# A hybrid attention kernel: the constants of its later stages and the second part of its attention weights are loaded at other places in the queue

## The edit

The load of `const` and `w_rest` (event "rest") is issued behind the store of the reciprocals during half 13, chunk 2, in place of half 12, chunk 3. The load of the second part of `w_att` is issued behind the stores of the query parts of unit 2, in place of behind the load of half 2.

```diff
@@ attention_events
         add(2 * b + 3, 4, ("r_load", b))
         add(2 * b + 3, 6, ("scale", b))
         add(2 * b + 4, 2, ("fuse", b))
-    add(HALVES - 4, 3, ("rest",))
+    add(HALVES - 3, 2, ("rest",))
     add(HALVES - 1, 3, ("pack", HALVES - 2))
@@ attention_stage, SyncE
                     else:
                         store_parts(sp, u, k, slice(0, UT), parts_stored)
+                    if (u, k) == (2, "q"):
+                        sp.dma_start(wa[:, first:], dram["w_att"][:, first:]).then_inc(w_out_loaded, 16)
                 elif e[0] == "store":
@@ attention_stage, SyncE, the event "load"
                     for j in range(AJ):
                         sp.dma_start(qbd[u % 2][32 * j:32 * j + n, :, j, cols].bitcast(F32),
                                      queries[j][0:n, :, cols]).then_inc(qk_loaded[v % 4], 16)
-                    if v == 2:
-                        sp.dma_start(wa[:, first:], dram["w_att"][:, first:]).then_inc(w_out_loaded, 16)
                 elif e[0] == "rest":
                     sp.wait_ge(work_mm, filled[("max", HALVES - 2, 1)])
                     sp.dma_start(const[:, P:], dram["const"][:, P:]).then_inc(mem["rest_loaded"], 16)
```

## What the kernel has to compute

```python
def _mha(x, w_in, b_in, w_out, b_out, num_heads):          # 16 heads of 8 features
    qkv = x @ w_in.T + b_in
    q, k, v = jnp.split(qkv, 3, axis=-1)
    ...
    scores = jnp.einsum('...qhd,...khd->...hqk', q, k)
    probs = jax.nn.softmax(scores, axis=-1)
    out = jnp.einsum('...hqk,...khd->...qhd', probs, v).reshape(lead + (L, E))
    return out @ w_out.T + b_out
...
g = _mha(x, w_in_g, b_in_g, w_out_g, b_out_g, NUM_HEADS)   # over all 256 tokens
xb = x.reshape(Bn, sub_num, sub_len, E)                    # windows of 16 tokens
l = _mha(xb, w_in_l, b_in_l, w_out_l, b_out_l, NUM_HEADS).reshape(Bn, Sn, E)
fused = jnp.concatenate([g, l], axis=-1)
return fused @ w_f.T + b_f
...
x = x + _L0_attn_a_ref(_layernorm(x), ...)   # the stage of the change
x = x + _L0_ffn_ref(_layernorm(x), ...)      # first use of the constants of later stages
x = x + _L0_attn_b_ref(_layernorm(x), ...)
x = x + _L0_ffn_ref(_layernorm(x), ...)
```

## The kernel as it stood

| what | value |
|---|---|
| time, median of 3 (lowest to highest) | 457.62 us (452.91 to 458.24) |
| profiled execution: its own time | 460.1 us |
| profiled execution: span of the core | 458.0 us |
| mean granted TensorE clock, share of full speed | 0.967 |
| TensorE matmul busy | 405.9 us, 89% of the span |
| VectorE busy | 280.2 us, 61% |
| ScalarE busy | 248.3 us, 54% |
| GpSimd busy | 112.2 us, 24% |
| transfers by the hardware queue q1 | 45.31 MB, 36.3% of 16 engines |
| second part of the attention weights, size | 576.0 KB, issue to landing 6.5 us |
| constants and weights of the later stages, sizes | 1,040.5 KB, to landing 7.6 us, and 1,271.0 KB, to landing 10.1 us |

### Its profile

One profiled execution on the slowest core, in us unless ns is written; L12 is line 12 of the kernel. 1 busy time (PEld: TensorE's weight loads), 2 busy tenths in 40 slices (PEclk: granted clock), 3 DMA queues, 4 the chain that ended last, 5 costly groups with the idle time before them and its releaser, 6 DMA issues. The chain is left out here.

```text
span 458.0 us, 9242 instructions
## 1 busy us (share of the span) xinstructions
PE 405.9 (89%) x3422; PEld 239.1 (52%) x3422; DVE 280.2 (61%) x699; ACT 248.3 (54%) x495; POOL 112.2 (24%) x152
## 2 busy tenths in 40 slices
PE   5788879899989999899899899879899989779991
PEld 5575446556555655555454633365455546554330
DVE  7857635547737475564605738679447486762866
ACT  6344435757556566657476756676442513234665
POOL 8380502916070340600011000005623102200000
PEclk9999959999999999999889899999999999999997
DMA  7795874566955678564611120000000000012003
GB/s 223 213 216 157 241 201 134 131 154 191 258 162 122 180 208 249 145 144 117 236 55 47 36 59 0 1 0 1 1 1 1 0 2 1 2 24 69 1 0 92
DMA packets 38044, 46.68 MB, mean 102 GB/s; under 512 B 4976, under 2 KB 28912, under 8 KB 37424
## 3 DMA queue, kind: packets, MB, share of 16 engines
q1 hardware_dynamic: 37136, 45.31, 36.3%
q10 hardware_dynamic: 864, 0.79, 0.6%
HBM read 25.93 MB, written 18.58 MB: 97 GB/s over the span
## 5 line engine op out<-in xcount | busy, mean ns | idle before, releaser
L795 ACT ACTIVATE a_probs<-a_st 128x512 f32<-128x512 f32 x192 | 107.1, 604 | 65.6 <-PE a_st L844 32.2
L690 DVE TENSOR_REDUCE a_mx<-a_work 128x2 f32<-128x512 f32 x128 | 83.7, 685 | 33.3 <-PE a_work L930 32.9
L930 PE MATMUL a_work<-a_kst,a_qbd 128*128 128x256 f32 x256 | 60.6, 322 | 2.0 <-DMA a_qbd<-scratch_parts 1.1
L611 POOL TENSOR_SCALAR w_rest<-const,a_own_head 128x256 f32<-128x256 f32 x56 | 50.9, 928 | 44.7 <-PE a_work L827 24.6
L844 PE MATMUL a_st<-a_qbd,a_kst 128*128 128x512 f32 x128 | 51.2, 418 | 8.4 <-DMA a_qbd<-a_mrow 5.0
L930 PEld LDWEIGHTS a_work<-a_kst,a_qbd 128*128 128x128 f32 x256 | 42.0, 190 | 31.1 <-DVE a_mx L690 20.0
L864 PE MATMUL a_pv<-a_probs,a_vx 128*32 128x256 f32 x512 | 41.8, 399 | 0.1
L621 POOL TENSOR_TENSOR a_o_nrm<-a_o_val,a_o_rec 128x512 f32<-128x512 f32 x7 | 9.0, 1281 | 110.6 <-DMA a_o_rec<-scratch_r 61.4
L848 PE MATMUL a_st<-a_qbd,a_kst 128*128 128x512 f32 x64 | 29.3, 498 | 2.8 <-DMA a_qbd<-a_mrow 2.5
L1602 DVE TENSOR_TENSOR r_masked<-r_s,const 128x1024 f32<-128x1024 f32 x16 | 19.4, 1214 | 18.6 <-PE r_s L1736 18.6
L844 PEld LDWEIGHTS a_st<-a_qbd,a_kst 128*128 128x128 f32 x128 | 23.7, 192 | 13.6 <-DMA a_qbd<-a_mrow 6.2
(11 more groups left out here) (211 smaller groups left out, 736.2 us busy)
## 6 DMA issues: line engine op xcount, KB each, us to landing
a_kst<-scratch_parts SPq DMA_DIRECT2D x16, 512.0 KB, 4.4
a_qbd<-scratch_parts SPq DMA_DIRECT2D x32, 128.0 KB, 4.4
a_qbd<-scratch_parts SPq DMA_DIRECT2D x32, 120.0 KB, 6.1
scratch_o<-a_o_raw SPq DMA_DIRECT2D x7, 512.0 KB, 2.8
scratch_parts<-a_khi SPq DMA_DIRECT2D x12, 256.0 KB, 3.0
scratch_parts<-a_qhi SPq DMA_DIRECT2D x12, 256.0 KB, 4.1
f_xp<-ln_xt SPq DMA_DIRECT2D x4, 512.0 KB, 5.8
a_o_rec<-scratch_r SPq DMA_DIRECT2D x7, 256.0 KB, 3.5
```

The costliest lines, as they stand in the source:

```text
L611: ins = nc.gpsimd.tensor_scalar(kbd[:, h, :], k_all[:, at:at + HT], own_head[:, h:h + 1], None, ALU.mult)
L690: nc.vector.tensor_reduce(mx[:, AJ * qt + j:AJ * qt + j + 2, g], bank[:, :].rearrange("p (h k) -> p h k", h=2), AX_X, ALU.max).then_inc(ma ...
L795: nc.scalar.activation(probs[n % 4][:, 512 * half:512 * (half + 1)], st[m % 3][:, :], ACT.Exp, scale=A_SCALE).then_inc(probs_ready, 1)
L930: ins = pe.matmul(bank[:, HT * i:HT * (i + 1)], q[:, g, j + i, at:at + P], k[:, g, HT * b:HT * (b + 1)], start=True, stop=True)
```

## On the chip

Faster: a run takes 0.74% less time than it did.

The kernel with the change takes 452.77 us (median of 20, 450.2 to 458.06), against 456.81 us (median of 20, 452.91 to 462.15) for the kernel before, measured beside it. The ratio is 0.9926, with a 95% interval of 0.9902 to 0.995: 3.4 us faster by the ratio, 2.3 to 4.5 us. The two profiled executions differ by more, 458.0 against 450.3 us of span. The traced execution of before (460.1 us, mean granted clock 0.967) is one of the slow ones, more than 1.5% above the fastest, and those are left out of the ratio. So the difference of the two spans is not the effect of the change.

A forecast was written before the change was run, and what follows sets the result against it. TensorE was taken to set the pace unless a transfer is late, with all transfers in one queue. From 457.6 us, 2.8 (net of 2 to 4) and 1.0 were subtracted, giving 453.8 us, range 449 to 458.5.

The forecast's parts named there:

- The main cause: Before half 14's scores: putting the maxima row ahead of the 1,271 KB weights removes stall and half clock, 1.9 + 3.3 = 5.2 us.
- The first wrong step: At batch 5's product: reciprocals still return behind the loads, at 229 to 230 us, so 1 to 2 us of waiting return.
- the strongest on the other side: Reciprocals near 231, TensorE waits 3 us, clock falls (3.3 us), attention weights late for output-weight fold: 1.5 us slower, 459 us.
- The second wrong step: After the stall before half 14's scores: clock 0.50 from 226.2 to 233.0 us, estimated to cost about 3.3 us.
- The early place: At unit 2's stores: attention weights issued behind them no longer compete with half 2's keys and queries; chain about 1 us earlier.
- That TensorE still stalls more than 2 us there: At the wait for unit 2's stores: TensorE's stall stays above 2 us, so its clock of 0.53 afterwards stays.

## Review

### Why the prediction was right in its total and wrong in two of its terms

**The total.** Forecast were 453.8 us and a gain of 3.8 us; measured were 452.77 us (median) and a ratio of 0.9926, which is 3.4 us (2.3 to 4.5). The direction and the size hold. The median is 1.0 us below the forecast mainly because the kernel before measured 456.81 us over 20 executions and not 457.6. That the size holds is partly luck, as the two wrong steps below show.

**The main cause: the 2.3 MB of constants for the later stages no longer stand in the queue ahead of two small transfers that TensorE waits for, the maxima row of half 14 and the store of the reciprocals of batch 5.** This was forecast, and it is shown. With the constants' load moved alone the kernel measured 0.9947 (0.9916 to 0.9978) of the time before, 2.4 us less (1.0 to 3.8). TensorE's wait before the scores of half 14 went from 1.92 us to none. The stretch from the row of half 14 to the outputs of half 15 took 35.05 us before and 30.74 us with the constants' load moved, whether alone or with the other part of the change.

**Why the load had to go behind both small transfers.** With the load behind the maxima row of half 14 but ahead of the 32 KB of reciprocals, the kernel took 0.999 (0.9952 to 1.0028) of the time before. In its trace TensorE waited 1.89 us at the product of batch 5 instead (the product with the output weights, which needs those reciprocals), and ran at half clock (0.53) for 3.5 us behind that. The wait had only moved, and the stretch took 33.88 us. "DMA: Bandwidth & Descriptors" of the Trainium skill, in its section on queues, rings and completion order, states that every engine of a queue takes its descriptors in the order of the ring; the traces agree: the 32 KB landed 7.6 us after issue behind the constants and 2.2 us after issue ahead of them.

**The first wrong step: that 1 to 2 us of the wait come back at the product of batch 5.** The prediction let the loads start 3 us later (2.7 us, counted from the row of half 14), and had the reciprocals return as late as before, at 229 to 230 us. TensorE wanted the product when it was forecast to, 15.7 us after the row of half 14 (forecast 15.6), but GpSimd had the reciprocals 14.6 us after the row and not 15.6 to 16.6. The constants still delay them once: their way out took 2.2 us in place of 7.6, their way back 8.2 us in place of 3.3. Two smaller things made them earlier. The store was issued 0.6 us after VectorE began the reciprocals, in place of 2.1 us, as SyncE no longer had the two loads and then the row to issue first. And store and load together took 10.5 us (10.0 with the constants' load moved alone) in place of 11.1, for the constants landed sooner after issue, 5.7 and 8.9 us against 7.6 and 10.1 us. TensorE waited 0.24 us, so nothing of weight comes back. With the load between the row and the store both gains are small or missing (1.6 us and 11.1 us), and GpSimd had the reciprocals only 16.2 us after the row. The case that the prediction named as the strongest on the other side, a wait of 3 us there and the clock falling again, is what the load at the place in between did in milder form.

**The second wrong step: that half clock follows the wait, for 3.3 us, in the average execution.** The lower level (1.2 GHz) did follow it in the one trace that the prediction had: 0.50 over 6.8 us, in an execution of 460.1 us where the median is 456.81. In two other traces with the constants still at the old place, TensorE waited 1.35 and 1.64 us and the clock was 1.00 behind the wait; the stretch was 32.36 and 32.65 us there. Against the 30.74 us without a wait, the wait by itself costs 1.6 to 1.9 us, and wait and half clock together cost 4.3 us, not 5.2. With the wait filled by 7 matmuls whose results are unused and the clock at 1.00, the kernel still measured 0.9993 (0.9956 to 1.0029) of the time before; half clock in every execution would have made it 0.5% faster, just outside the interval. The granted clocks of the executions behind these ratios say the same. Half clock over 6.8 us takes 3.4 of 455 us, 0.0075, off an execution's mean clock. The average of these means was 0.9761 before and 0.9747 with the constants' load moved, 0.9758 before and 0.9789 with the 7 matmuls, each with a standard error of about 0.001: nowhere is the whole 0.0075 won, though falls of the clock elsewhere enter these means too. One trace of three with half clock makes, as a rough estimate, 1.75 + 2.55 / 3 = 2.6 us for the average execution, near the 2.4 us measured. The prediction put 5.2 us for wait and clock and took 2.4 us off for what comes back; the first was too large for the average, the second was not there, and that the two errors nearly cancel is luck.

What decides whether the clock falls stays open. It fell behind waits of 1.92 us and, at the product of batch 5, 1.89 us, and did not behind 1.35 and 1.64 us, so the length of the wait may decide it as well as chance; no run set the length. "TensorE: Matmul & The Clock Gate" of the Trainium skill states, in its part on the HAM clock gate, that what watches TensorE's activity runs freely and isn't aligned to the kernel, so that the moment of a change differs from run to run. The traces here are in keeping with that and do not prove it: the same instructions, a wait of 1.35 to 1.92 us, and both outcomes.

**The early place: 1.0 us was forecast, at most about half of that is in the traces, and the timing can't tell it from nothing.** From the issue of half 2's load to the issue of the next load behind unit 2's stores it takes 58.27 - 43.33 = 14.94 us before, and 57.90 - 43.21 = 14.69 us after. Over all traces it is 14.64 to 15.43 us with the attention weights at the old place, 14.44 and 14.69 us with them moved: 0.5 us between the means, no more than the spread of the first group. The stores do start 0.6 us sooner behind the issue of half 2's load with the weights moved (6.95 and 7.24 us, against 7.40 to 8.03), but from there to the next load it takes 0.2 us more. With another 432 KB at the old place it is 14.64 us, and the kernel took 0.9992 (0.9957 to 1.0028) of the time before. The second part of the weights moved alone gave 0.9977 (0.9937 to 1.0018). Whether this part adds anything stays open.

**That TensorE still stalls more than 2 us there, and that its clock of 0.53 afterwards stays, was wrong for the trace after**, which has 1.77 us and a clock of 1.00. But that isn't the change's doing. In that execution the clock was low, 0.72 from 40 to 46 us, ahead of the moved load, TensorE arrived 1.3 us later at the wait, and the wait was so much shorter. The kernel with the constants at the place in between, whose attention weights are not moved, shows the same: clock 0.52 from 40 to 46 us, and 1.00 from 58 to 68 us. The trace after is 3.8 us ahead at 74 us, and 2 us are left of that at 211 us; since the moved weights shift the chain by 0.5 us, most of it is put down to the clock and not to the change.

### What to carry to other kernels

- In a shared queue, put a bulk load behind every small transfer whose landing a busy engine waits for, and follow each of those to the engine that uses it. Of a store and its reload only one stood behind the load in either order (7.6 and 3.3 us, or 2.2 and 8.2 us); what counted was how soon both were issued and landed. Behind one of two such transfers the load gave no gain that the timing could tell (0.999, 0.9952 to 1.0028); behind both, 2.4 us.
- Price a wait by its own length. The half clock seen behind it in one trace was missing in two others of the same wait; look at a second trace before it is put into the sum.
- Two profiled executions of kernels that differ by under 2% are compared by a stretch that holds the changed work and begins and ends away from falls of the clock elsewhere, not by their spans: here 35.05 against 30.74 us for the stretch, 458.0 against 450.3 us for the spans, and 3.4 us by many executions.

### What the runs showed of the hardware that was not expected

- In the eight traces the clock fell at one of two places early in the kernel, and never at both; why is not shown. In the five traces with a clock of 1.00 from 40 to 46 us, the wait on unit 2's stores on TensorE lasted 3.17 to 3.94 us, and low clock followed between 58 and 72 us. In the three traces with a low clock between 40 and 46 us, that wait was 1.77, 1.36 and about 0 us, and the clock was 1.00 afterwards. Windows of the kernel with the constants' load in between show the second kind:

```profile
40.00:46.00 6.00, 5.89 (x70) 3.54 (x71) 0.85 (x2) 1.01 (x2) 0.00 (x0) 0.52 0.45 108
58.00:68.00 10.00, 8.79 (x64) 5.51 (x62) 5.02 (x8) 4.84 (x14) 0.00 (x0) 1.00 0.70 193
```

- 432 KB more, issued right behind 1 MB of loads and 576 KB of weights, did not delay the landing of those loads: 7.53 us to the next step that waits for them, against 7.72 us.
- The two large loads landed 1.9 and 1.2 us sooner after issue (5.7 and 8.9 us against 7.6 and 10.1 us) when the four small transfers of the row and the store of the reciprocals went out ahead of them. It was not the store: with the row alone ahead of them they landed sooner still, 4.9 and 7.6 us after issue. What made the difference was not isolated further.
